# Attention with float16 query and key parts, resident values, and a copied high half of the probabilities

**Profile.** The page is one execution under the profiler, slowest core; times in us unless marked ns, Lnnn a source line. Parts: engine busy times, 40 slices in busy tenths (PEclk is TensorE's granted clock), DMA queues, the critical chain, the costliest instruction groups (busy, mean ns, idle before and its releaser), DMA issues. The chain is left out here.

```text
span 970.6 us, 22204 instructions
## 1 busy us (share of the span) xinstructions
PE 813.6 (84%) x9046; PEld 650.0 (67%) x9046; DVE 750.9 (77%) x1137; ACT 638.4 (66%) x830; POOL 575.1 (59%) x353
## 2 busy tenths in 40 slices
PE   5779999999999999999999999999998100999700
PEld 2337878788888888878788888877776100889600
DVE  5676999899999999999999999998996810555322
ACT  4337887788878888888878878887796300444302
POOL 3306777677777777777777767777785175000074
PEclk9898999999999999999999999999998555999955
DMA  7993609554360724516163360724005011122112
GB/s 207 233 246 100 130 28 195 100 132 86 77 132 26 161 52 106 116 48 157 24 139 82 76 137 27 157 51 106 4 3 180 4 44 58 43 59 62 42 51 76
DMA packets 65682, 91.15 MB, mean 94 GB/s; under 512 B 7344, under 2 KB 48432, under 8 KB 65456
## 3 DMA queue, kind: packets, MB, share of 16 engines
q1 hardware_dynamic: 46384, 76.92, 34.0%
q10 hardware_dynamic: 17152, 8.59, 3.8%
q0 software_dynamic: 2048, 4.23, 1.4%
HBM read 22.47 MB, written 16.78 MB: 40 GB/s over the span
## 5 line engine op out<-in xcount | busy, mean ns | idle before, releaser
L467 POOL TENSOR_TENSOR pl<-p,ph 128x896 f16<-128x896 f32 x256 | 485.7, 1899 | 214.7 <-ACT ph L378 214.7
L507 DVE TENSOR_REDUCE mx<-mps 128x1 f32<-128x1024 f32 x256 | 311.7, 1218 | 52.4 <-PE mps L237 51.5
L377 ACT ACTIVATE p<-sps 128x1024 f32<-128x1024 f32 x256 | 263.9, 1031 | 121.8 <-PE sps L226 119.6
L378 ACT ACTIVATE ph<-sps 128x1024 f16<-128x1024 f32 x256 | 262.2, 1024 | 0.0
L511 DVE TENSOR_TENSOR pl<-p,ph 128x128 f16<-128x128 f32 x256 | 240.7, 943 | 2.1 <-ACT ph L378 2.1
L299 PEld LDWEIGHTS ops<-vbuf,ph 128*128 128x128 f16 x2048 | 187.2, 97 | 73.3 <-issue 59.1
L299 PE MATMUL ops<-vbuf,ph 128*128 128x65 f16 x2048 | 217.7, 194 | 2.0 <-DVE ao L549 2.0
L301 PE MATMUL ops<-vbuf,ph 128*128 128x64 f16 x2048 | 215.7, 195 | 0.0
L303 PE MATMUL ops<-vbuf,pl 128*128 128x65 f16 x2048 | 214.5, 192 | 0.0
L225 PE MATMUL sps<-q_hh,k_hl 128*128 128x512 f32 x512 | 205.7, 402 | 1.9 <-issue 1.4
L226 PE MATMUL sps<-q_lm,k_h 65*128 65x512 f32 x512 | 204.5, 399 | 0.0
(11 more groups left out here) (155 smaller groups left out, 942.4 us busy)
## 6 DMA issues: line engine op xcount, KB each, us to landing
q_hh<-hi SPq DMA_DIRECT2D x64, 256.0 KB, 4.8
v_dram<-vt ACTq DMA_DIRECT2D x16, 516.0 KB, 9.0
vbuf<-v_dram SPq DMA_DIRECT2D x16, 516.0 KB, 3.4
q_lm<-lo SPq DMA_DIRECT2D x32, 256.0 KB, 4.9
k_hl<-hi SPq DMA_DIRECT2D x32, 256.0 KB, 5.3
k_hl<-lo SPq DMA_DIRECT2D x32, 256.0 KB, 5.1
k_h<-hi SPq DMA_DIRECT2D x32, 256.0 KB, 5.4
w<-in_w1T SPq DMA_DIRECT2D x8, 352.0 KB, 4.2
```

Of the source, the lines that this page charges most:

```text
L377: nc.scalar.activation(p32[:, q % 4, :], sps[:, buf % 2, :], ACT.Exp, bias=EXP_BIAS, scale=SCALE)
L378: nc.scalar.activation(ph[:, q % 4, :], sps[:, buf % 2, :], ACT.Exp, bias=EXP_BIAS, scale=SCALE).then_inc(s_exp, 1)
L467: nc.gpsimd.tensor_tensor(pl[:, c % 4, 0:POOL_COLS], p32[:, c % 4, 0:POOL_COLS], ph[:, c % 4, 0:POOL_COLS], ALU.subtract).then_inc(s_subp, 1)
L507: nc.vector.tensor_reduce(mx[:, slot, qt:qt + 1], mps[:], AX.X, ALU.max).then_inc(s_mx, 1)
```

**Timings so far.**

| what | before |
|---|---|
| median of 3 runs (lowest, highest) | 976.85 us (973.78, 977.1) |
| the profiled execution | 972.3 us, its span 970.6 us |
| TensorE matmul busy | 813.6 us, 84% |
| TensorE weight load busy | 650.0 us, 67% |
| VectorE busy | 750.9 us, 77% |
| ScalarE busy | 638.4 us, 66% |
| GpSimd busy | 575.1 us, 59% |
| mean granted TensorE clock | 0.921 of full speed |

**Task.**

```python
q = (x @ Wq).reshape(b, s, N_HEADS, HEAD_DIM)
k = (x @ Wk).reshape(b, s, N_HEADS, HEAD_DIM)
v = (x @ Wv).reshape(b, s, N_HEADS, HEAD_DIM)
dot = jnp.einsum('bihd,bkhd->bhik', q, k)
w = jax.nn.softmax(dot / jnp.sqrt(jnp.float32(HEAD_DIM)), axis=-1)
a = jnp.einsum('bhij,bjhd->bihd', w, v).reshape(b, s, N_HEADS * HEAD_DIM)
x = _layernorm(x + (a @ Wo + bo))
...
x = _layernorm(x + ffn(x))   # gate, top 2 of 8 experts, silu(a) * g @ w2
```

**Change tried.**

- The scaled projections' high and low parts (`hi`, `lo`), the operands made of them (`q_hh`, `q_lm`, `k_hl`, `k_h1`) and the negated maxima become float16. The scales come from the largest magnitudes of x, Wq, Wk and Wv, and the exponential takes the product of the inverse scales as its factor.
- Values stay in SBUF (`v`) instead of going to DRAM and back.
- Wq and Wk are loaded and split once, at the start, instead of for each pair.
- ScalarE takes one exponential of a score tile, to float32; the float16 high half is a copy of it, issued one step later, behind the next tile's exponential. The score buffer is released by that one exponential.
- GpSimd subtracts all 1024 columns; VectorE none.

```diff
-        hi = sb("hi", [P, 2, S], F32R)
-        lo = sb("lo", [P, 2, S], F32R)
-        q_hh = sb("q_hh", [P, 2, 2, S], F32R)
...
+        hi = sb("hi", [P, 2, S], F16)
+        lo = sb("lo", [P, 2, S], F16)
+        q_hh = sb("q_hh", [P, 2, 2, S], F16)
...
-        vbuf = sb("vbuf", [P, 2, TB, 2, VW], F16)
+        v = sb("v", [P, T, H, VW], F16)
...
+        wqk, wv = p32[:, 0:2, :], p32[:, 2, :]
...
-            def load_values(row, par):
-                sp.dma_start(vbuf[:, par], io["v_dram"][row:row + 1, :, :, :].rearrange(
-                    "o p t (a c) -> p (o t) a c", a=2)).then_inc(s_v, 16)
...
-            def exps(c, n):
+            def exps(n):
                 act.wait_ge(s_scores, n + 1)
-                buf = q = n if c is None else c
-                nc.scalar.activation(p32[:, q % 4, :], sps[:, buf % 2, :], ACT.Exp, bias=EXP_BIAS, scale=SCALE)
-                nc.scalar.activation(ph[:, q % 4, :], sps[:, buf % 2, :], ACT.Exp, bias=EXP_BIAS, scale=SCALE).then_inc(s_exp, 1)
+                nc.scalar.activation(p32[:, n % 4, :], sps[:, n % 2, :], ACT.Exp, bias=EXP_BIAS,
+                                     scale=escale[:, 0:1]).then_inc(s_exp, 1)
+
+            def high_parts(n):
+                act.wait_ge(s_exp, n + 1)
+                nc.scalar.copy(ph[:, n % 4, :], p32[:, n % 4, :]).then_inc(s_ph, 1)
...
-                nc.scalar.copy(hi[:, k // 2, k % 2 * 512:(k % 2 + 1) * 512], src).then_inc(s_hi, 1)
+                nc.scalar.activation(hi[:, k // 2, k % 2 * 512:(k % 2 + 1) * 512], src, ACT.Copy,
+                                     scale=scales[:, k // 2:k // 2 + 1]).then_inc(s_hi, 1)
...
-            def store_values(t):
-                act.wait_ge(s_vlo, 2 * t + 2)
...
+                    if PCH * pp + s + LEAD_S < PAIRS * PCH:
+                        exps(PCH * pp + s + LEAD_S)
+                    if PCH * pp + s + LEAD_S - 1 < PAIRS * PCH:
+                        high_parts(PCH * pp + s + LEAD_S - 1)
...
-                nc.gpsimd.tensor_tensor(pl[:, c % 4, 0:POOL_COLS], p32[:, c % 4, 0:POOL_COLS],
-                                        ph[:, c % 4, 0:POOL_COLS], ALU.subtract).then_inc(s_subp, 1)
+            def low_parts(n):
+                pool.wait_ge(s_ph, n + 1)
+                nc.gpsimd.tensor_tensor(pl[:, n % 4, :], p32[:, n % 4, :], ph[:, n % 4, :],
+                                        ALU.subtract).then_inc(s_subp, 1)
...
-                nc.vector.tensor_tensor(pl[:, c % 4, POOL_COLS:], p32[:, c % 4, POOL_COLS:],
-                                        ph[:, c % 4, POOL_COLS:], ALU.subtract).then_inc(s_subv, 1)
...
+            for k, (loaded, part) in enumerate(((s_wq, wqk[:, 0, :]), (s_xT, xT[:]), (s_wk, wqk[:, 1, :]), (s_wv, wv))):
+                dve.wait_ge(loaded, 16)
+                nc.vector.tensor_reduce(tops[:, (1, 0, 2, 3)[k]:(1, 0, 2, 3)[k] + 1], part, AX.X, ALU.max,
+                                        apply_absolute_value=True).then_inc(s_top, 1)
...
+            nc.vector.reciprocal(scales[:], bound[:]).then_inc(s_bound, 1)
+            dve.wait_ge(s_bound, 4)
             for k in range(4):
-                rest_of_piece(k, k, k + 1, p_banks[k])
+                rest_of_piece(k, k + 1, p_banks[k])
```

More of the change, by code:

```diff
@@ L25 @@
 V_TOP = 32768.0
-POOL_COLS = 896
+QK_TOP = 4096.0
+MAX_UNIT = 32768.0
 CH = 8
 PCH = 2 * CH
+HALF = PAIRS // 2
 LEAD_S = 3
@@ L34, with jobs_of, has, first_job @@
 P1_TILE = 8
-V_BUFS = 4
 JOBS = {1: ("maxima", 1), 2: ("project", 0), 4: ("project", 1), 6: ("project", 2), 8: ("project", 3),
         10: ("maxima", 0), 11: ("turn", 0), 12: ("add", 0), 13: ("turn", 1), 14: ("add", 1)}
[L39 to L45, removed]
+def jobs_of(pp):
+    def has(kind, k):
+        if kind == "project":
+            return pp + 2 < PAIRS
+        if kind == "maxima":
+            return k == 1 or pp + 1 < PAIRS
+        return pp > 0
+    left = [(slot, kind, k) for slot, (kind, k) in JOBS.items() if has(kind, k)]
     return {slot: (kind, k, number) for number, (slot, kind, k) in enumerate(left)}
[L49 to L56, removed]
+def first_job(pp):
+    return PRO_MISC + sum(len(jobs_of(i)) for i in range(pp))
 F_CHUNKS = [(0, 128), (128, 128), (256, 96)]
@@ L68, in attention @@
         xT = sb("xT", [P, T * P], F32)
-        wv = sb("wv", [P, H * HD], F32)
         bo = sb("bo", [P, D], F32)
-        tops = sb("tops", [P, 2], F32)
-        alltops = sb("alltops", [P, 2], F32)
-        bound = sb("bound", [P, 1], F32)
-        vinv = mem["vinv"]
[L75 to L79, removed]
+        tops = sb("tops", [P, 4], F32)
+        alltops = sb("alltops", [P, 4], F32)
+        shares = sb("shares", [P, 3], F32)
+        bound = sb("bound", [P, 3], F32)
+        scales = sb("scales", [P, 3], F32)
+        escale = sb("escale", [P, 1], F32)
+        vinv = mem["vinv"]
+        wqk_hi = sb("wqk_hi", [P, 2, H * HD], F32R)
+        wqk_lo = sb("wqk_lo", [P, 2, H * HD], F32R)
         xT_hi = sb("xT_hi", [P, T * P], F32R)
         xT_lo = sb("xT_lo", [P, T * P], F32R)
-        hi = sb("hi", [P, 2, S], F32R)
-        lo = sb("lo", [P, 2, S], F32R)
-        q_hh = sb("q_hh", [P, 2, 2, S], F32R)
-        q_lm = sb("q_lm", [P, 2, 2, S], F32R)
-        k_hl = sb("k_hl", [P, 2, 2, S], F32R)
-        k_h1 = sb("k_h1", [P, 2, 2, S], F32R)
-        vbuf = sb("vbuf", [P, 2, TB, 2, VW], F16)
+        hi = sb("hi", [P, 2, S], F16)
+        lo = sb("lo", [P, 2, S], F16)
+        q_hh = sb("q_hh", [P, 2, 2, S], F16)
+        q_lm = sb("q_lm", [P, 2, 2, S], F16)
+        k_hl = sb("k_hl", [P, 2, 2, S], F16)
+        k_h1 = sb("k_h1", [P, 2, 2, S], F16)
+        v = sb("v", [P, T, H, VW], F16)
         mx = sb("mx", [P, 2, TB], F32)
-        negm = sb("negm", [TB, 2, P], F32R)
+        negm = sb("negm", [TB, 2, P], F16)
         p32 = sb("p32", [P, 4, 1024], F32)
@@ L154, in _ @@
                 spread_head(1, a)
[L155 to L194, removed]
@@ L196, in _ @@
-            for it in range(PAIRS // 2):
-                turn_of_pairs(it, it == PAIRS // 2 - 1)
-                if it == 0:
+            for pp in range(PAIRS):
+                par = pp % 2
+                wo_row = pp % HALF * P
+                if pp:
+                    sp.wait_ge(s_misc, first_job(pp))
+                    sp.wait_ge(s_wo, 16 * pp)
+                sp.dma_start(mem["wo"][:, par, :], io["Wo"][wo_row:wo_row + P, :]).then_inc(s_wo, 16)
+                if pp + 2 < PAIRS:
+                    sp.wait_ge(s_used, first_job(pp) + 5)
+                    for a in range(2):
+                        sp.wait_ge(s_scores, PCH * pp + CH * (a + 1))
+                        sp.wait_ge(s_head[a], 96 * pp + 192)
+                        spread_head(par, a)
+                if pp == 1:
@@ L228, in scores, with maxima @@
                 mm.then_inc(s_scores, 1)
[L230 to L234, removed]
+            def maxima(item):
+                pp, i = divmod(item, PCH)
+                a, qt = divmod(i, TB)
+                par = pp % 2
+                if qt == 0:
+                    pe.wait_ge(s_head[a], 96 * pp + 96)
+                if item:
                     pe.wait_ge(s_mx, item)
@@ L248, in values_of, with project_early, project @@
                                      wv[:, h * 512:(h + 1) * 512], start=True, stop=True).then_inc(s_vps, 1)
-            def project_early(batch, k, bank):
+            def project_early(it, k, bank):
+                x = slice(k % 2 * 512, k % 2 * 512 + 512)
+                nc.tensor.matmul(bank, wqk[:, k // 2, it * P:(it + 1) * P], xT[:, x], start=True,
+                                 stop=True).then_inc(s_misc, 1)
+            def project(pp, k, job):
+                batch, it = divmod(pp, HALF)
                 x = slice(batch * S + k % 2 * 512, batch * S + k % 2 * 512 + 512)
-                nc.tensor.matmul(bank, wqk[:, k // 2, :], xT[:, x], start=True, stop=True).then_inc(s_misc, 1)
-            def project(batch, k, job):
-                x = slice(batch * S + k % 2 * 512, batch * S + k % 2 * 512 + 512)
+                w = slice(it * P, (it + 1) * P)
                 pe.wait_ge(s_used, job)
-                nc.tensor.matmul(misc[:], wqk_hi[:, k // 2, :], xT_hi[:, x], start=True, stop=False)
-                nc.tensor.matmul(misc[:], wqk_hi[:, k // 2, :], xT_lo[:, x], start=False, stop=False)
-                nc.tensor.matmul(misc[:], wqk_lo[:, k // 2, :], xT_hi[:, x], start=False,
+                nc.tensor.matmul(misc[:], wqk_hi[:, k // 2, w], xT_hi[:, x], start=True, stop=False)
+                nc.tensor.matmul(misc[:], wqk_hi[:, k // 2, w], xT_lo[:, x], start=False, stop=False)
+                nc.tensor.matmul(misc[:], wqk_lo[:, k // 2, w], xT_hi[:, x], start=False,
                                  stop=True).then_inc(s_misc, 1)
@@ L283, in project_output, with values @@
                 mm.then_inc(s_misc, 1)
-            def values(par, a, c, n, pair):
+            def values(pp, a, c, n):
+                batch, it = divmod(pp, HALF)
```

(206 more changed lines are left out.)

136 lines of the change are left out of this document (39 added, 97 removed).

**Outcome.** The edit saved 3.4% of the run time.

The changed kernel takes 941.69 us (median; lowest 940.67, highest 943.02) against 975.32 us before (971.26 to 977.1) in the same comparison: a ratio of 0.9662, 95% interval 0.9626 to 0.9698, faster by 33.6 us. The profiled execution spans 938.9 us, against 970.6 before.

A forecast was written before the change was run, and what follows sets the result against it. TensorE was taken to bound the attention steps: 0.10 and 0.07 us saved, 0.02 us of stalls, net 0.14 us by 256, 36 us, plus about 3 us at the start, gave 938 us, 8 times in 10 between 915 and 962.

The forecast's parts named there:

- The matmul distances: Attention steps on TensorE: float16 matmuls of 512 columns take 0.217 us, saving 0.10 us a step; float16 weights remove 0.07 more.
- TensorE's own saving: TensorE in each attention step: 0.10 us from six float16 matmuls and 0.07 us from the first two behind the values.
- The step's length: Attention steps: 78 GpSimd operations in 200 us make a step 2.56 us, which falls to about 2.40 us.
- The stalls: Attention steps: exponential, copy and subtraction must fit into two steps, about 4.4 of 4.8 us; 0.02 us of stalls counted.
- ScalarE: ScalarE in the attention steps: a copy of about 1.0 us replaces its second exponential, so it stays near 2.11 us.
- GpSimd: GpSimd in the attention steps: subtracting all 1024 columns takes 2.17 us instead of 1896 ns for 896, plus a small gap.
- Start and end: Start: loses stores and reloads of the values, waits for the scales, about 3 us gained; routing and expert part behind untouched.
- The net: All attention steps: 0.14 us saved in each of 256 steps, 36 us.
- The slower end: Attention steps: the longer chain starves TensorE; at 2.65 us a step the kernel takes about 1000 us; chance of slower 0.08.

**Why the prediction came out, and which of its sizes were off.**

**The main cause.** The attention steps are bound by TensorE, and float16 query and key parts let its matmuls start closer together. That format alone, in the kernel before, gave 952.96 us against 979.79. One exponential with a late copy, and GpSimd subtracting all 1024 columns in place of VectorE, were worth little by themselves (975.42 against 979.79), but VectorE held the format alone back, and without that load TensorE runs on. Both together gave 935.45 against 971.3, or 3.7%, where the parts alone gave 2.7% and 0.5%. That is the whole effect of the change (941.69 against 975.32).

**The matmul distances (right).** The prediction took 0.217 us from start to start for a float16 matmul of 512 columns instead of 0.233, and another 0.07 us off the first two float32r matmuls behind the values. Measured: 0.218 us, and in a step without a job (such as a projection) 0.43 us for those two instead of 0.54. The Trainium skill (TensorE: Matmul & The Clock Gate, section "Weight-path perf modes — Fast Weight Load (FWL) and DoubleRow") says that fast weight loading is on for 128 weights whose type isn't FP32, with about twice the speed measured. The traces agree: the weight loads of the score matmuls fell from a mean of 189 ns (float32r, which the profile lists as f32) to 98 ns. How much of the closer starts comes from the loads, and how much from the float16 columns, no run separated.

**TensorE's own saving (mis-sized term).** The prediction had 0.17 us a step, from matmul distances alone. In the change with the copy issued at once behind its own exponential, TensorE is busy 200.00 of 200 us, and a pair of heads (16 steps) takes 39.05 us against 41.62: 0.16 us a step. But about 0.3 us of these 2.57 us a pair are waits on VectorE that the kernel before had: the late copy and GpSimd's 1024 columns alone brought a pair from 41.62 to 41.33 us. So the matmuls gave about 0.14 us a step. The 0.07 us was counted in every step, though it comes off only where the matmuls of the maxima stand right behind the values. In the four steps with a projection, the projection's float32r matmuls stand there, and their first two starts stayed 0.31 and 0.32 us apart. Such a step fell from 2.93 to 2.84 us, a step without a job from 2.23 to 2.04.

**The step's length (a little off).** The prediction counted 78 operations in 200 us, 2.56 us a step; the distance between pairs gives 2.60 us. The stretch cut the 16-step period, whose steps with and without jobs differ by nearly a microsecond (2.2 to 3.1 us). After the change it is 2.48 us instead of the forecast 2.42.

**The stalls (mis-sized term).** The prediction checked that exponential, copy and subtraction fit into two average steps, 4.4 of 4.8 us, and allowed 0.02 us of stalls a step. The chain was right: from the next tile's exponential, behind which the copy stands, to the value products it took 4.32 us, and 4.5 us with the 0.20 us by which that exponential follows the value products two steps ahead. Measured stalls: 39.70 - 39.05 = 0.65 us a pair, 0.04 us a step. The average hides where they happen. At two places of a pair a step of 2.04 us and one of 2.15 us follow each other, 4.2 us together, and there the low part comes 0.3 us late. In all, the steps of the change take 623.4 us and those with the copy at once 612.2: the late copy gives back 11 us.

**ScalarE (missed).** It was to stay near 2.11 us a step; by the same way of counting it came to 181.86/82 = 2.22 us. The exponential whose factor is read from SBUF takes 1114 ns, and 1025 ns with a constant factor in the kernel that has the late copy alone. This lies in the chain above: with float16 parts, the late copy and a constant factor, the two stalls were 0.22 us each instead of 0.31. The copy, forecast at 1.0 us, took 1.035.

**GpSimd (right).** Forecast 2.17 us for 1024 columns, measured 2.133.

**Start and end (gain not seen).** Some 3 us were to be gained at the start. The first matmul of probabilities and values came 1.2 us earlier (79.3 us against 80.5). It came at 86.5 us with the late copy alone and at 71.8 us with both parts, though both kernels load and compute the values as the kernel before does; so the 1.2 us, from one trace each, is not resolved, nor is the 1.0 us more behind the last one (235.2 to 237.8 us in all the kernels). The trace shows a term that the forecast put at nothing: Wq and Wk are now split at the start, which takes VectorE 7.7 us. From 30 to 80 us the DMA share fell from 1.01 to 0.14, as forecast, but VectorE was busy 42.54 us instead of 34.52. What the scales cost there wasn't tried by itself.

**The net.** 0.14 us by 256 steps, 36 us, was forecast for the steps; they gave 31.5 us, 0.12 us a step. Of the 0.14, the matmuls gave 0.03 us less and the stalls took 0.02 us more. Waits on VectorE that went away, and that the prediction didn't count, made up 0.02 us of this; that part is luck. With the start, 39 us were forecast and 33.6 us came. The slower end, in which the longer chain starves TensorE to 2.65 us a step, did not come: only two steps of 16 wait.

**What to carry to other kernels.**

Where matmuls follow each other without gaps, look at the distance between starts before and after a change of type: 0.016 us each, and 0.07 us where a float32r matmul directly followed float16 ones, were most of a gain of over 3% here. Such a price at a switch of type counts only in the steps where the switch really goes. When a tile passes through several engines and back, check the slack at the shortest steps in a row, not at the average. Moving a copy "one step later" is no free pipelining: the copy then waited for the scores of the next tile, and issuing it at once gave another 11 us of the steps.

**What the runs showed of the hardware that was not expected.**

- VectorE's subtraction of 128 columns, both inputs in SBUF, took 0.28 us with GpSimd idle and up to 2.0 us; in one place it began at 457.47 us, inside a GpSimd subtraction that ran from 456.53 to 458.43, and ended at 458.57. In the kernel before, 231 of 256 such operations began inside GpSimd's, and all but one of them ended about 0.15 us behind its end. A whole reduction of 1024 columns from PSUM took 1.20 to 1.23 us at any time in the steps. The Trainium skill (SBUF — State Buffer, section "SBUF: two separate sides") says that a VectorE operation with two SBUF inputs and a GpSimd operation that reads SBUF exclude each other for a whole instruction. The times agree with it. The start of the changed kernel shows it at its worst: VectorE's split of the first of the two weight matrices (1024 columns) began at 27.24 us and ended at 33.75, behind two GpSimd operations of which the second ran to 32.66; the split of the other, with GpSimd idle, took 1.21 us.
- An exponential of 1024 columns with its factor read from SBUF took 1114 ns instead of 1025 ns with a constant one.
- A copy that directly follows the exponential whose output it reads started 1.14 us behind that exponential's start, against 1.01 us for a copy of another, finished tile (medians, 200 to 600 us).
